# Tridiagonalization in a fused graph layer: panel updates that begin at the current column rounded down to 32

## What was changed

The panel update of step k begins at `first_live(k)` = (k + 1) rounded down to a multiple of 32, instead of at c0: the second half of the panel is copied, the product formed and the tile added to from that column on. The first half of the panel (`panx[:, 0]`, the rows), the number of instructions and their waits stay. Columns of the tile left of `first_live(k)` belong to steps that are done, and keep their former values. Inside a tile of 128 columns the start goes through 0, 32, 32, 64, 64, 96, 96 at k + 1 = 17, 33, 49, ..., 113, and through 0, 0, 32, 32, 64, 64, 96, 96 in the later three tiles.

```diff
+def first_live(k):
+
+    return (k + 1) // 32 * 32
...
                     act.activation(panx[:, 0, t0 * P:], bank[1][0:2 * NB, t0 * P:], ACT.Copy)
-                    act.activation(panx[:, 1, t0 * P:], bank[2][0:2 * NB, t0 * P:], ACT.Copy).then_inc(panx_sb, 1)
+                    act.activation(panx[:, 1, first_live(k):], bank[2][0:2 * NB, first_live(k):], ACT.Copy).then_inc(panx_sb, 1)
...
                     for t in range(t0, NT):
-                        pe.matmul(bank[4 + t][:, c0:], panx[:, 0, t * P:(t + 1) * P], panx[:, 1, c0:], start=True, stop=True).then_inc(update_ps, 1)
+                        pe.matmul(bank[4 + t][:, first_live(k):], panx[:, 0, t * P:(t + 1) * P], panx[:, 1, first_live(k):], start=True, stop=True).then_inc(update_ps, 1)
...
                         dve.wait_ge(update_ps, adds)
-                        m = V.tensor_tensor(lap[:, t, c0:], lap[:, t, c0:], bank[4 + t][:, c0:], ALU.add)
+                        m = V.tensor_tensor(lap[:, t, first_live(k):], lap[:, t, first_live(k):], bank[4 + t][:, first_live(k):], ALU.add)
```

## What the kernel has to compute

```python
def _L1_gnn_ref(features, A, W1, b1, W2, b2):
    deg = jnp.sum(A, axis=0) + jnp.sum(A, axis=1) - jnp.diagonal(A)
    d_inv_sqrt = jnp.where(deg > 0, jax.lax.rsqrt(deg), 0.0)
    L_norm = d_inv_sqrt[:, None] * (jnp.diag(deg) - A) * d_inv_sqrt[None, :]
    _, U = jnp.linalg.eigh(L_norm)          # 512 x 512
    agg = jnp.einsum('mn,bnd->bmd', U.T, features)
    h = jax.nn.relu(agg @ W1 + b1)
    return jnp.einsum('nm,bmd->bnd', U, h @ W2 + b2)

x = _layernorm(x + _L0_gnn_ref(x, adj, ...))
x = _layernorm(x + _L1_gnn_ref(x, adj, ...))
```

## The kernel as it stood

| | |
|---|---|
| median of 3 runs | 6159.31 us (6153.65 to 6160.04) |
| profiled execution, own time | 6150.05 us |
| its span | 6147.9 us |
| busy PE / PE weight loads / DVE / ACT / POOL | 54% / 38% / 70% / 15% / 13% |
| chain that ended last: DVE / PE / issue / ACT | 53% / 37% / 6% / 2% |
| PE bank L482 in that chain | 2% |
| granted TensorE clock, in each stretch from 1000 to 3600 us | 0.50 |
| L482, mean of a matmul pass (two to a matmul) at 512 / 128 columns | 1072 / 496 ns |
| L482, mean of a weight load (two to a matmul) | 320 ns |

### Its profile

One profiled execution on the slowest core, in us unless ns is written; L12 is line 12 of the kernel. 1 busy time (PEld: TensorE's weight loads), 2 busy tenths in 40 slices (PEclk: granted clock), 3 DMA queues, 4 the chain that ended last, 5 costly groups with the idle time before them and its releaser, 6 DMA issues.

```text
span 6147.9 us, 78861 instructions
## 1 busy us (share of the span) xinstructions
PE 3290.3 (54%) x19000; PEld 2342.0 (38%) x19000; DVE 4304.7 (70%) x27212; ACT 932.4 (15%) x4314; POOL 790.6 (13%) x3424
## 2 busy tenths in 40 slices
PE   7877738888888888777777730000002212230476
PEld 4333226565566666666666630000002212120243
DVE  1222286666677777888888889999968888889534
ACT  2432201111122222222222210000000000000000
POOL 0000001111111111111100014444430000000000
PEclk9988855555555555555555555555555555565578
DMA  2000000000000000000000000000000000000000
GB/s 55 0 0 0 0 0 1 1 1 1 1 1 1 1 1 1 1 1 1 1 1 1 1 1 1 1 1 1 1 1 0 0 0 0 0 0 0 0 0 27
DMA packets 20805, 17.38 MB, mean 3 GB/s; under 512 B 6544, under 2 KB 16784, under 8 KB 20368
## 3 DMA queue, kind: packets, MB, share of 16 engines
q1 hardware_dynamic: 20368, 12.65, 0.8%
HBM read 8.41 MB, written 4.20 MB: 2 GB/s over the span
## 4 chain that ended last, share of the span: by engine, by line
DVE 53%; PE 37%; issue 6%; ACT 2%; SPq 1%; POOL 0%; DMA 0%; DVEq 0%; ACTq 0%; POOLq 0%
PE bank L487 9%; PE bank L436 5%; PE bank L499 5%; PE bank L491 3%; DVE qp L1193 2%; PE bank L470 2%; PE bank L438 2%; DVE ycol L934 2%; DVE dif L1546 2%; PE bank L482 2%; DVE ts L966 1%; DVE qp L1183 1%; DVE tau_row L950 1%; DVE jcol L958 1%; DVE gated L948 1%
## 5 line engine op out<-in xcount | busy, mean ns | idle before, releaser
L487 PE MATMUL bank<-lapw,hid 128*32 128x160 f32 (+3 forms) x10200 | 660.3, 421 | 61.2 <-DVE lapw L907 17.8
L524 PE MATMUL bank<-diag,blk 128*128 128x32 f32 (+1 forms) x96 | 23.3, 416 | 1041.4 <-DVE diag L1310 1030.0
L487 PEld LDWEIGHTS bank<-lapw,hid 128*32 128x32 f32 x10200 | 395.1, 163 | 190.7 <-DVE lapw L969 83.0
L499 PE MATMUL bank<-xp,ones 128*128 128x1 f32 x1020 | 298.9, 362 | 277.9 <-DVE xp L958 277.9
L524 PEld LDWEIGHTS bank<-diag,blk 128*128 128x128 f32 x96 | 21.4, 327 | 1043.5 <-DVE diag L1310 1031.9
L219 POOL TENSOR_TENSOR sq<-hid,ltm 128x4 f32<-128x4 f32 (+3 forms) x510 | 101.0, 198 | 2324.3 <-DVE hid L961 2265.7
L497 PE MATMUL bank<-xp,ones 128*128 128x1 f32 x1020 | 299.0, 362 | 185.4 <-DVE xp L940 185.4
L436 PE MATMUL bank<-hid,onehot 128*128 x504 | 328.2, 769 | 120.0 <-DVE ga L736 67.2
L499 PEld LDWEIGHTS bank<-xp,ones 128*128 128x128 f32 x1020 | 255.3, 311 | 321.6 <-DVE xp L958 321.6
L497 PEld LDWEIGHTS bank<-xp,ones 128*128 128x128 f32 x1020 | 255.3, 311 | 229.1 <-DVE xp L940 229.1
L470 PE MATMUL bank<-xn,ones 128*128 128x2 f32 x1020 | 299.3, 363 | 18.5 <-DVE xn L887 17.6
(11 more groups left out here) (729 smaller groups left out, 8493.1 us busy)
## 6 DMA issues: line engine op xcount, KB each, us to landing
out_x<-xs SPq DMA_DIRECT2D x16, 256.0 KB, 3.3
lapw<-in_adj SPq DMA_DIRECT2D x1, 1024.0 KB, 5.9
bias_rows<-in_L_gnn_bg SPq DMA_DIRECT2D x8, 64.0 KB, 5.6
hid<-lz SPq DMA_DIRECT2D x32, 1.0 KB, 1.7
bias_rows<-in_L_gnn_b SPq DMA_DIRECT2D x4, 64.0 KB, 5.7
wg<-in_L_gnn_Wg SPq DMA_DIRECT2D x2, 64.0 KB, 11.0
wg<-in_L_gnn_W SPq DMA_DIRECT2D x2, 64.0 KB, 3.6
xs<-in_x SPq DMA_DIRECT2D x1, 0.5 KB, 19.7
```

The lines of the kernel that those rows point to most:

```text
L487: m = pe.matmul(bank[1][32 * q:32 * q + 32, 0:(T + 1) * 32].rearrange("p (u i) -> p u i", i=32), acols[:, t, k:k + 1].to_broadcast([P, 32] ...
L499: pe.matmul(bank[2][:, 4 * NB:4 * NB + 1], ones[:, 0:P], xp[:, 1:2], start=True, stop=True).then_inc(vp_ps, 1)
```

## On the chip

The edit hardly moved the run time (-0.26%).

| | before | after |
|---|---|---|
| median | 6157.60 us (6153.30 to 6160.04, 9 runs) | 6140.67 us (6137.40 to 6144.43, 9 runs) |
| ratio | | 0.9974, 95% interval 0.9965 to 0.9983 |
| span of the profiled execution | 6147.9 us | 6140.3 us |

The time fell by 16.9 us, 0.27% (the interval is 10 to 22 us).

The account below looks back on a forecast made before the run. One serial path through the 31 panel updates was taken to bound the kernel. Savings of 12.8, 1.6 and 1.3 us sum to 15.7, less about 1 for one-tile updates: about 14.7 us, giving 6145 us, between 6138 and 6152.

Parts of the forecast that it names:

- One serial path in each update: In the 31 panel updates, copies, matmuls, last add and next step's matmuls form one chain; time taken from a matmul shortens the end.
- 12.8 us from the matmuls: Update matmuls: 3840 columns dropped over all tiles, at 3.3 ns a column, save 12.8 us.
- Only the last add of an update counts (1.6 us), and the second copy (1.3 us): Other adds overlap the matmuls; the last add saves 1.04 ns a column, ScalarE's second copy 0.84 ns.
- About 1 us off for the updates of one tile: Eight updates with one tile left, 128 to 32 columns: weight loads of 0.32 us may set a floor, costing about 1 us.
- The way to 6175 us: Rival: each of 76 narrower matmuls openly pays 0.2 us a pass, two passes, 30 us more; called unlikely, slower 0.03.
- The clock stays at 0.50: TensorE's granted clock was to stay at 0.50 after the change, as in the whole phase of the updates.

## Looking back

### Why the prediction was right: the product's columns were on the path, at their full price

The main cause of the gain is that the product's matmuls run one after another on the path that sets the end, so the 3840 columns dropped from them come off at 3.33 ns each, except for the 384 columns in the updates of a single tile, which come off at half of that. With only the matmuls narrowed the 31 updates took 12.16 us less; with only ScalarE's second copy and VectorE's adds narrowed, 2.89 us less; with all three, as in the change, 15.09 us less. The measured median fell by 16.9 us with an interval of 10 to 22 us, from 6157.6 to 6140.7 us.

- *One serial path in each update, so every saving there reaches the end.* Right. The updates became 15.09 us shorter, and the steps between them kept their 2412.4 us (2412.3 after). Nothing was given back. In the change's own trace VectorE still idles 0.80 us before an add of 416 columns, waiting for TensorE.
- *12.8 us from the matmuls, 3.3 ns a column.* The price was right: with each matmul issued twice, 28672 columns more made the updates 95.57 us longer, 3.33 ns a column. In the change the price holds down to 160 columns, the narrowest product with more than one tile: with T = 4, 3 and 2 (T is the number of tiles left), the three terms together (3.33 T for the matmuls, 1.04 for the last add and 0.84 for the second copy, in ns a column, times 384 columns) give 5.84, 4.56 and 3.28 us, and the updates became 5.87, 4.56 and 3.27 us shorter.
- *Only the last add of an update counts (1.6 us), and the second copy (1.3 us).* Right: 2.9 us predicted for the two, 2.89 us measured with only them narrowed, and 0.70 to 0.75 us of it for each T, whether an update has four adds or one. The other adds shrank as much, into a longer wait.
- *About 1 us off for the updates of one tile, where the weight loads may set a floor.* This is the term that was mis-sized, by 0.4 us: the place and the reason were right, the size was a guess. T = 1 gave 1.39 us where the columns alone make 384 x 5.21 ns = 2.00 us, so 0.6 us are lost, and all of it at the matmuls: with only them narrowed these updates gave 0.64 us, 1.67 ns a column, half of the price. In these traces a float32 matmul is two passes with a weight load each. At every width from 128 to 32 columns the second pass of a lone matmul ended 0.21 to 0.22 us after the first, the pace of its weight load (whose record is longer, 0.32 us); so only the first pass's columns show. From the start of the matmul to the add went 0.83 us at 128 columns and 0.66 us at 32, 1.8 ns a column. With that term the sum is 15.1 us, against 14.7 as predicted.
- *The way to 6175 us: narrower pieces break the even pace, and each pass pays a fixed part of 0.2 us openly, 30 us in all.* It did not happen. The fixed part was also read too low: the straight line through the two means that it is taken from (1072 ns at 512 columns, 496 ns at 128) leaves 0.30 us a pass, 46 us in all, while 0.2 us is what the record of a 512-column pass has above its pace (1072 - 853 ns). Neither came into the open. Of that rival only a floor is real, and only below 128 columns: with all updates cut to their last 32 columns the adds of two neighbouring tiles began 0.43 us apart, 0.21 us for each of the two passes, which is what 128 columns take (128 x 1.67 ns).
- *The clock stays at 0.50.* It did: between 1000 and 3500 us TensorE was granted 0.50 before and after, and 96 columns fewer brought the adds 0.32 us closer together, the same 3.3 ns a column.

Two sections of the Trainium skill bear on the two prices. The page "TensorE: Matmul & The Clock Gate", section "LDWEIGHTS (loading the stationary operand)", says that the time of a weight load goes by its columns and not by its rows. The trace agrees: between 980 and 3560 us the update's loads of 32 rows by 128 columns took 321 ns in the mean, and the steps' loads of 128 by 128 took 311 to 332 ns. For the length itself the page states P / 1.2, 107 ns for 128 columns; here a float32 load at the granted clock of 0.50 (1.2 GHz) was paced at 0.21 us, twice that, and the measurement decides. The page "FP8 and Floating Point Precision", section "TensorE Precision Notes", says that true float32 makes four passes through the array. The trace shows two records to a matmul, but together they take 3.33 ns a column, which is four cycles of 1.2 GHz, so in the total it agrees.

What stays open: the two kernels' timed difference (16.9 us) and that of the updates (15.1 us) agree only within the interval, and nothing in the traces gives the 1.8 us between them to the change. The measured 6140.7 us lie 4 us below the predicted 6145: 1.7 us of that because the median before came out at 6157.6 us in nine runs and not at 6159.3 as in three, 0.4 us by the mis-sized term, and these 1.8 us. The rest of the kernel is no exact measure: the stages ahead of the first update, the same in all six kernels, took from 989.0 to 998.0 us, and those behind the last from 2596.1 to 2606.0 us. Both were long where the granted clock was low. Between 300 and 600 us it was 0.88 where the first stages took 989 us and 0.85 or 0.86 where they took 995 to 998 us; in the 100 us that begin 320 us before the end it was 0.69 to 0.71 where the last stages took 2596 to 2599 us and 0.64 to 0.67 where they took 2605 to 2606 us. Why the clock differed is not shown, nor why the steps between the updates took 1.6 to 2.1 us more in the four experiments at the same granted clock of 0.50.

### What to carry to other kernels

Where one engine's pieces pace a pipeline and the other engine idles before each of its own, price the columns dropped from the pacing engine in full, and those of the follower only once, for its last piece. Take the price from the distance between the starts of the follower's pieces and not from the mean length of a record: a 512-column pass is recorded with 1072 ns and costs 853 ns (half of 1.71 us). Narrowing a matmul pays in full down to the width at which its weight load takes as long, here 128 columns. In a small change measure the stage from the traces of both kernels, since the rest of a long kernel may scatter by as much as the change gives (here the rest took from 5998.9 to 6016.4 us in six executions, and the change gave 15 us).

### What was not expected of the hardware

A lone float32 matmul of two passes still gains from being narrowed below 128 columns, at about half the price a column (0.17 us for 96 columns), while in a row of matmuls the weight loads hold the pace at 0.21 us a pass. And TensorE's granted clock in stages far from the change was not the same in each execution (0.85 to 0.88 between 300 and 600 us, 0.64 to 0.71 near the end), with instructions that were the same.
